# A two-layer decoder on one core: one layer normalisation in place of two, first-batch heads first, and folded centring in the second cross-attention

## Chip, cores and metric

The kernel runs on one core of a Trainium2 chip. The metric is the device time of one launch in microseconds (us): 979.11 us is the median of three runs of the kernel before (976.42 to 980.09).

## The reference

Eight batches (B) of 56 query tokens (Q) with 128 channels (C), and for each batch 1,500 context rows (S) of 96 channels (CC). Six blocks follow one another, each of the form `x = x + block(layernorm(x))`:

```
x = x + L0_attn (LN(x))            # linear attention and a gelu MLP
x = x + L0_xattn(LN(x), ctx)       # cross-attention, 16 heads, clipped scores
x = x + L0_ffn  (LN(x))            # quantised gate/up/down
x = x + L1_attn (LN(x))            # four gated recurrent (scan) layers with rmsnorm
x = x + L1_xattn(LN(x), ctx)       # cross-attention, 16 heads of 64
x = x + L1_ffn  (LN(x))            # quantised gate/up/down

def L1_xattn(x, ctx):
    xn = LN(x) * g_x + b_x                       # a second LN directly on the first
    cn = LN(ctx) * g_c + b_c                     # every context row is normalised too
    q, k, v = heads(xn @ Wq), heads(cn @ Wk), heads(cn @ Wv)
    return merge(softmax(q k^T / 8) v) @ Wo
```

Every LN subtracts the mean and divides by sqrt(variance + 1e-5).

## The kernel before

The program is written engine by engine, in an order fixed by hand; semaphores tie the engines together (`wait_ge`, `then_inc`). Channels lie on partitions, the 448 columns are batch times query.

**The second cross-attention** multiplies Wq Wk^T (KG) and Wv Wo (VO) out beforehand, per head, so that raw normalised context rows serve as keys and values. Before its loop come: the end of the scan layers; `norm(4)` and `norm(5)` (TensorE L628, ScalarE L1222, VectorE L1494), the two layer normalisations in a row, each a centring matmul, Square, a mean matmul, Ln, Exp and a multiplication; the gain and bias of the normalised rows (L1959); and `heads_q` (L769, L1260, L1571), in which TensorE makes the queries of one head for all eight batches at once (448 columns, two recorded passes because the data are fp32) and VectorE and ScalarE take turns copying them into QT. `attend1` (L909, L1331, L1740) starts with `first_rows`: for each of seven groups of 128 query rows of batch 0, three matmuls against all 1,500 keys, and a maximum over the row by VectorE (L1598); `key_sizes` (L1593) takes the largest key per channel. From these a shift per row is made (`flip_max` L828, `shift` L1618), written out and read back by SyncE's queue (L464 to L471), and used as an extra row of the queries.

Then eight batches of twelve steps run, one step for each 125 context rows. In step kt of batch b:

- TensorE: `scores` (L834, six matmuls of 448 columns), `values` of two steps before (L852, six), a `row_step` of batch b+1 (L814, two matmuls for row maxima; for kt 10 and 11 already of batch b+2), at kt 9 `flip_max` and `turn01`, at kt 4 `turn2` (transposes of context rows, L608).
- ScalarE: `main` (L1310), the exponentials twice, about 1.9 us; and at certain kt the copies and square roots of later batches.
- GpSimd: the low part of the exponentials (L598), 2.1 us a step.
- VectorE: `row_max` (L1607) for each row step, `final_max` and `shift` at kt 8 and 9, and the context's layer normalisation. For batch b+3, `c_sum` at kt 10 (L1723 and the small L1725) and `c_centre` at kt 11 (L1730, 1,152 elements a partition); for batch b+2, `c_squares` at kt 0 (L1734) and `c_scale` at kt 2 (L1738). ScalarE's part of it is one Square of the whole tile (L1302) and Ln and Exp (L1306, L1308).

`LATE` says which row step of which batch stands at which kt. Two row steps of batch 1 are made before the loop. A row step waits for the maximum of the row step before (`max_ready`).

```
LATE = {10: (2, 0), 11: (2, 1), **{i: (1, i + 2) for i in range(9)}}
...
                        scores(b, kt)
                        if kt == FLIP and b + 1 < B:
                            flip_max(b + 1)
                        if kt >= LAG:
                            values(b, kt - LAG)
...
                        if kt in LATE and b + LATE[kt][0] < B:
                            row_step(b + LATE[kt][0], LATE[kt][1])
```

The context of batches 0 and 1 is normalised earlier, inside the four **scan layers** (i = 0 to 3). Each layer ends with a chain of small steps of two halves of the columns; ScalarE's last of them, `inverse(1, 2 * i + 2)`, is followed by the gates of the next layer, which begin with an activation table load (L1421). At the ends of layers 1 and 3 stands ScalarE's Square of one batch, at that of layer 2 a `root`; VectorE's sums and centring stand at the same places, after `next_norm`.

**At the end of each cross-attention** (`finish`, L867 and L1700) the last batch is treated by itself: VectorE or ScalarE copies its sums, TensorE picks the denominators (L873, 14 one-column passes), VectorE inverts, TensorE spreads them (L879), VectorE multiplies (L1715); then the output projection runs over 16 heads with 448 columns each (L976 in the first, L1098 in the second). In the first cross-attention a guard against NaN is computed amid the heads (L975) and read by four short VectorE instructions (L1822 to L1825) before L1827 reads the projection.

Of the kernel before, what the change touches and what calls it, by code (L numbers as in the profile page):

```python
# [20 lines left out]
ALU = mybir.AluOpType  # L21
# [4 lines left out]
N = B * Q  # L26
# [5 lines left out]
H = 16  # L32
# [72 lines left out]
LATE = {10: (2, 0), 11: (2, 1), **{i: (1, i + 2) for i in range(9)}}  # L105
# [13 lines left out]
def decoder_kernel(nc, p, out):  # L119
    with ExitStack() as ctx:  # L120
# [41 lines left out]
        col_eps = sb("col_eps", [128, 1])  # L162
        col_clamp = sb("col_clamp", [128, 1])
# [168 lines left out]
        bias7 = plain("bias7", [NR, B, 128], "KG")  # L332
# [21 lines left out]
        def _(sp):  # L354
# [103 lines left out]
            sp.wait_ge(on("qt_copied0"), H // 2)  # L458
            sp.wait_ge(on("qt_copied1"), H // 2)
            sp.dma_start(bias1.rearrange("(a b) n -> a b n", a=1), QT[CC:CA, :, :]).then_inc(on("row_stored"), 16)  # L460
            sp.wait_ge(on("row_stored"), 16)
            sp.dma_start(bias7[:, :, :], bias1.rearrange("b (r c) -> r b c", r=NR)).then_inc(on("row_loaded"), 16)

            def shift_row(b):  # L464
# [4 lines left out]
                sp.wait_ge(on("row_stored"), 16 * (b + 2))  # L469
# [8 lines left out]

            shift_row(0)
            raw_context(2)  # L480
# [23 lines left out]
        def _(pool):  # L504
# [20 lines left out]
            link(pool.memset(col_eps[:, :], EPS))  # L525
            link(pool.memset(Ypad[:, :, :], 0.0))
# [75 lines left out]
        def _(pe):  # L602
# [166 lines left out]
            def heads_q(src):  # L769

                for h in range(H):
                    if h >= 4:
                        pe.wait_ge(on("qt_copied%d" % (h % 2)), (h - 4) // 2 + 1)
                    mm(bank(h % 4, N)[0:CA, :], KG[:, h, :], src, start=True, stop=True).then_inc(on("qt_made"), 1)
# [53 lines left out]
            def flip_max(n):  # L828
                pe.wait_ge(on("max1_final"), n + 1)
                pe.wait_ge(on("row_loaded"), 16)  # L830
                mm(bank(1, 128)[0:NR, :], MX[n % 2][:, 0:NR], negident[:, :], start=True, stop=False)
                mm(bank(1, 128)[0:NR, :], ident[0:NR, 0:NR], bias7[:, n, :], start=False, stop=True).then_inc(on("shift_made"), 1)

            def scores(b, kt):  # L834

                g = b * KT + kt
                if kt == 0:
                    pe.wait_ge(on("row_loaded"), 16 + 32 * (b + 1))
                    pe.wait_ge(on("q_split"), b + 1)
                    pe.wait_ge(on("ct_split"), 2 * b + 2)  # L840
# [40 lines left out]

            def attend0():
# [23 lines left out]
                for what in FINISH.values():  # L906
                    finish(0, B - 1, what)

            def attend1():  # L909
                pe.wait_ge(on("k_ones"), 3)  # L910
                for r in range(NR):
                    first_rows(r)
                flip_max(0)
                turn01(1)
                row_step(1, 0)
                row_step(1, 1)
                pe.wait_ge(on("k_ones"), 4)
                for b in range(B):
                    for kt in range(KT):
                        scores(b, kt)  # L920
                        if kt == FLIP and b + 1 < B:
# [7 lines left out]
                        if kt in LATE and b + LATE[kt][0] < B:  # L929
                            row_step(b + LATE[kt][0], LATE[kt][1])  # L930
# [4 lines left out]
                for what in FINISH.values():  # L935
                    finish(1, B - 1, what)
# [35 lines left out]
            for h in range(H):  # L972
                if h == H // 2:
                    pe.wait_ge(on("um_ready"), 2)
                    mm(bank(3, B), T2[0:CA, 0:128], um[:, :], start=True, stop=True).then_inc(on("guard_made"), 1)  # L975
# [1052 lines left out]
```

## Time and profile before

| | before |
|---|---|
| median of 3 runs | 979.11 us (976.42 to 980.09) |
| the profiled execution | 982.34 us |
| its span, first to last instruction | 980.6 us |
| mean granted TensorE clock | 0.886 of 2.4 GHz |
| TensorE busy | 810.0 us (83%) |
| VectorE busy | 663.4 us (68%) |
| ScalarE busy | 513.9 us (52%) |
| GpSimd busy | 245.2 us (25%) |
| last chain by engine | PE 61%, DVE 24%, ACT 7%, DMA 5%, issue 2% |

PE is TensorE's matmuls, PEld its weight loads, DVE VectorE, ACT ScalarE, POOL GpSimd, SP SyncE. A row of the timeline has start us, duration us, engine, line, operation, output<-input with partitions x elements, count, and in brackets the idle time before and what ended it. A row of stretches has from:to, its length, the busy us and (x instructions) of PE, PEld, DVE, ACT and POOL, then the granted TensorE clock (1.00 is 2.4 GHz, 0.50 is 1.2 GHz), the share of DMA time and GB/s. Matmuls follow each other sooner than their recorded durations say, because they are pipelined.

### The profile page before, as it was taken

The numbers are of one execution on the slowest core, as the hardware profiler recorded it, in microseconds if no ns is written. First come the engines' busy times: TensorE is split into PE (matmuls) and PEld (weight loads), VectorE is DVE, ScalarE is ACT, GpSimd is POOL, SyncE is SP. The second block draws the span as 40 slices with busy tenths as digits, with TensorE's granted clock in tenths as the row PEclk, the third lists the DMA queues.
The fourth block names the chain that finished last, engine by engine and source line by source line (L and its number), as shares of the span: only waits on it lengthen the run. The fifth ranks groups of instructions, "written<-read, shape, count | busy, mean of one in ns | idle before, by whom it ended". The sixth has DMA issues, their size and how long they took to land.

```text
span 980.6 us, 9843 instructions
## 1 busy us (share of the span) xinstructions
PE 810.0 (83%) x3476; PEld 569.4 (58%) x3476; DVE 663.4 (68%) x878; ACT 513.9 (52%) x812; POOL 245.2 (25%) x149
## 2 busy tenths in 40 slices
PE   5567999999999987467676675889999899999852
PEld 3345656555656544346566433767777677778621
DVE  2837889988999834725656536878879779671136
ACT  1342666666665602335666430767768677677302
POOL 4250000000000010000000100557566576677500
PEclk9575999999999986579988775799999999999975
DMA  5436345544551115010000000001011010000000
GB/s 141 107 71 134 85 113 114 135 101 97 124 125 41 30 32 193 18 30 1 0 1 0 0 3 24 21 5 43 2 43 42 3 43 18 3 20 21 1 0 10
DMA packets 48190, 48.93 MB, mean 50 GB/s; under 512 B 32102, under 2 KB 41774, under 8 KB 48140
## 3 DMA queue, kind: packets, MB, share of 16 engines
q1 hardware_dynamic: 42876, 45.71, 19.1%
q10 hardware_dynamic: 5265, 2.60, 1.1%
q8 instruction: 28, 0.46, 0.2%
q14 instruction: 21, 0.17, 0.1%
HBM read 28.67 MB, written 0.50 MB: 30 GB/s over the span
## 4 chain that ended last, share of the span: by engine, by line
PE 61%; DVE 24%; ACT 7%; DMA 5%; issue 2%; SPq 0%; ACTq 0%; POOLq 0%; POOL 0%; DVEq 0%
PE ps L716 11%; PE ps L863 10%; PE ps L800 4%; PE ps L680 4%; PE ps L608 3%; PE ps L702 3%; DMA scratch<-SH 3%; PE ps L848 3%; PE ps L847 3%; PE ps L849 3%; PE ps L1062 3%; DVE MXC L1607 2%; DVE MX L1634 2%; DVE raw L1730 2%; PE ps L1098 1%
## 5 line engine op out<-in xcount | busy, mean ns | idle before, releaser
L598 POOL TENSOR_TENSOR PL<-P,PH 125x896 fp32r<-125x896 f32 x96 | 207.8, 2168 | 155.8 <-ACT PH L1319 155.7
L716 PE MATMUL ps<-prob_room,CX 125*97 125x448 f32 (+1 forms) x384 | 177.0, 543 | 0.0
L1203 ACT ACTIVATE prob_room<-ps,col_top 125x448 f32<-125x448 f32 x192 | 119.7, 632 | 48.2 <-PE ps L702 48.2
L1676 DVE SCALAR_TENSOR_TENSOR prob_room<-prob_room 125x448 f32<-125x448 f32 x192 | 112.3, 618 | 23.7 <-ACT prob_room L1203 17.9
L1316 ACT ACTIVATE P<-ps,col_top 125x896 f32<-125x896 f32 x96 | 96.7, 1007 | 57.7 <-PE ps L849 56.9
L1634 DVE TENSOR_REDUCE MX<-ps 112x1 f32<-112x1500 f32 x64 | 109.3, 1712 | 15.4 <-PE ps L680 14.8
L702 PE MATMUL ps<-QS,KS 98*125 98x224 f32 x384 | 117.3, 388 | 1.0 <-DMA QS<-scratch 0.9
L1607 DVE TENSOR_REDUCE MXC<-ps 128x2 f32<-128x1000 f32 (+1 forms) x77 | 88.1, 1144 | 31.6 <-PE ps L800 31.6
L702 PEld LDWEIGHTS ps<-QS,KS 98*125 98x125 f32 x384 | 71.4, 191 | 58.1 <-issue 47.5
L1319 ACT ACTIVATE PH<-ps,col_top 125x896 fp32r<-125x896 f32 x96 | 96.0, 1000 | 0.0
L680 PE MATMUL ps<-KS,QS 96*112 96x500 f32 x192 | 71.2, 482 | 6.0 <-DVE MX L1634 6.0
L863 PE MATMUL ps<-PH,CXH 125*97 125x448 f32 x192 | 71.2, 371 | 1.5 <-POOL PL L598 1.5
L863 PE MATMUL ps<-PL,CXH 125*97 125x448 f32 x192 | 70.1, 365 | 0.0
L863 PE MATMUL ps<-PH,CXL 125*97 125x448 f32 x192 | 70.1, 365 | 0.0
L586 POOL MEMSET CTH<- 1x1500 f32 x2 | 2.6, 1343 | 263.7 <-PE ps L702 263.7
L800 PE MATMUL ps<-CTH,QH 97*128 97x500 f32 x126 | 46.8, 460 | 18.7 <-DVE MXC L1607 11.6
L847 PE MATMUL ps<-QH,CTH 97*125 97x448 f32 x144 | 54.3, 377 | 0.0
L848 PE MATMUL ps<-QL,CTH 97*125 97x448 f32 x144 | 53.9, 374 | 0.0
L849 PE MATMUL ps<-QH,CTL 97*125 97x448 f32 x144 | 53.8, 374 | 0.0
L716 PEld LDWEIGHTS ps<-prob_room,CX 125*97 125x97 f32 x384 | 52.7, 167 | 1.7 <-issue 1.7
L592 POOL MEMSET third<- 1x1500 f32 x1 | 1.3, 1342 | 207.2 <-PE ps L1083 207.2
L680 PEld LDWEIGHTS ps<-KS,QS 96*112 96x112 f32 x192 | 33.3, 184 | 33.2 <-issue 22.3
(365 smaller groups left out, 1461.4 us busy)
## 6 DMA issues: line engine op xcount, KB each, us to landing
KS<-KH SPq DMA_DIRECT2D x64, 187.5 KB, 3.7
RB<-scratch SPq DMA_DIRECT2D x14, 448.0 KB, 3.8
KS<-KL SPq DMA_DIRECT2D x32, 187.5 KB, 3.9
raw<-in_ctx_dram SPq DMA_DIRECT2D x8, 562.5 KB
CX<-in_ctx_dram SPq DMA_DIRECT2D x7, 562.5 KB
prob_room<-scratch SPq DMA_DIRECT2D x16, 224.0 KB, 3.2
wide_room<-in_L_attn_Whg_dram SPq DMA_DIRECT2D x4, 768.0 KB, 7.8
prob_room<-in_L_attn_Wo_dram SPq DMA_DIRECT2D x4, 384.0 KB, 9.5
```

The source lines that it names most:

```text
L598: pool.tensor_tensor(PL[g % 3][:, :, :], P1[g % 2][:, :, :], PH[g % 3][:, :, :].bitcast(F32), ALU.subtract).then_inc(on("p_split"), 1)
L680: last = mm(bank(at + c, 500)[0:GW, :], QS[n % 3][0:96, j, h:h + 2, :], KS[n % 2][j][0:96, 500 * c:500 * c + 500], start=True, stop=True)
L702: last = mm(dst[:, 4 * Q * m:4 * Q * m + 4 * Q], KS[b % 2][j][:, KP * kt:KP * kt + KP], QS[b % 3][:, j, :, :], start=True, stop=True)
L716: mm(bank(6 + half, n)[0:CA, :], CX0[b % 4][:, kt, :], P[:, i % PB, 0:n], start=(kt == 0), stop=(kt == KT - 1)).then_inc(on("p_used"), 1)
L800: return mm(bank(at, 500), QH[n % 3][:, 128 * r:128 * r + 128], CTH[n % 3][:, 500 * j:500 * j + 500], start=True, stop=True)
L863: last = mm(bank(6 + half, HALF)[0:CA, :], c[:, kt, :], pr[:, half, :], start=(kt == 0 and n == 0), stop=(kt == KT - 1 and n == len(parts) ...
L1203: fn(P[:, i % PB, 0:HALF], bank(3 + i % SB, HALF)[0:KP, :], ACT.Exp, bias=col_top[0:KP, 0:1]).then_inc(on("p_made"), 1)
L1316: fn(P1[g % 2][:, :, :], src, ACT.Exp, bias=col_top[0:KP, 0:1])
L1319: fn(PH[g % 3][:, :, :], src, ACT.Exp, bias=col_top[0:KP, 0:1]).then_inc(on("p_made"), 1)
L1607: red(dst, ps[:, 512 * first:512 * (first + w)].rearrange("p (t c) -> p t c", t=w)[:, :, 0:500], AX.X, ALU.max).then_inc(on("max_ready"), 1)
L1634: red(MX[n % 2][0:GW, g:g + 1], ps[0:GW, 512 * at:512 * at + 1536].rearrange("p (j c) -> p j c", j=3)[:, :, 0:500], AX.XY, ALU.max, negate ...
L1676: stt(P[:, i % PB, 0:HALF], P[:, i % PB, 0:HALF], TOP_EXP, LB[half][0:KP, :], ALU.min, ALU.max).then_inc(on("p_clipped"), 1)
```

## The change

Five parts, all of them in one diff:

- **One normalisation.** `norm(5)` goes. With v the variance, two layer normalisations are (x - mean) / sqrt(v (1 + eps) + eps^2), so `norm(4)` gets a scale and another bias and writes T1 directly.
- **First batch's heads and rows lead.** `heads_first` makes the queries of batch 0 for all 16 heads (56 columns each) into two banks, copied by one instruction each; `heads_rest` makes the other seven batches' (392 columns), nine heads between the groups of `first_rows` and seven after `flip_max(0)`, copied by ScalarE. The bias rows of batch 0 travel first. `key_sizes(0)` moves ahead of `norm(4)`, and the load of batch 2's context ahead of the queries' copies on SyncE's queue. The two row steps of batch 1 move from before the loop into its first steps.
- **Folded centring.** The context is no longer centred: the matrix that turns Wk and Wv (DG) contains the centring. VectorE keeps `c_sum` (without L1725) and `c_scale`; `c_centre` and `c_squares` go. ScalarE gets a small `mean` and, instead of one Square, twelve of 96 elements with the mean as bias and the sum as accumulated output.
- **Order of the loop.** Row step 10 stands ahead of `values` at kt 8; `ROOT`, `SCALE`, `ABS`, `SPLIT` and `NORMAL` move.
- **The others fill the gaps at the ends.** The output projection of batches 0 to 6 runs while the last batch is finished (`last_batch`), and that of the last batch (56 columns) after it. In the first cross-attention the guard moves behind it.

```diff
-SQUARES, ROOT, SCALE, SUM, CENTRE, SQUARE = 0, 1, 2, 10, 11, 11
-HIGH, LOW, SIZES, CAST, SPLIT, NORMAL = 3, 4, 5, 5, 6, 7
-COPY, ABS, INVERSE = 1, 1, 4
+SUM, MEAN, ROOT, SCALE = 10, 10, 4, 6
+SQUARES = {11: (3, 0), 0: (2, 3), 1: (2, 6), 2: (2, 9)}
+HIGH, LOW, SIZES, CAST, ABS, SPLIT, NORMAL = 3, 4, 5, 5, 6, 9, 11
+COPY, INVERSE = 1, 4
...
-LATE = {10: (2, 0), 11: (2, 1), **{i: (1, i + 2) for i in range(9)}}
+EARLY = {8: (1, 10)}
+LATE = {10: (2, 0), 11: (2, 1), **{i: (1, i + 2) for i in range(8)}}
+EARLY0 = {0: (1, 0), 1: (1, 1), 3: (1, 4), 8: (1, 10)}
+LATE0 = {1: (1, 2), 2: (1, 3), 3: (1, 5), 10: (2, 0), 11: (2, 1), **{i: (1, i + 2) for i in range(4, 8)}}
...
+            def heads_first(src):
+
+                pe.wait_ge(on("ct_split"), 2)
                 for h in range(H):
+                    last = mm(bank(6 + h // 8, Q, Q * (h % 8))[0:CA, :], KG[:, h, :], src[:, 0:Q], start=True, stop=True)
+                    if h % 8 == 7:
+                        last.then_inc(on("qt_made"), 1)
+            def heads_rest(h, src):
+                pe.wait_ge(on("qt_copied%d" % (h % 2 if h < 2 else 1)), 1 if h < 2 else h)
+                mm(bank(6 + h % 2, N - Q)[0:CA, :], KG[:, h, :], src[:, Q:N], start=True, stop=True).then_inc(on("qt_made"), 1)
...
+            def out_heads(l, b0, b1, heads):
+                w = b1 - b0
+                for h in heads:
+                    last = mm(bank(5, Q * w, Q * b0), VO[l][:, h, :], QT[:, b0:b1, Q * h:Q * h + Q], start=(h == 0), stop=(h == H - 1))
+                return last
+            def last_batch(l):
+                pe.wait_ge(on("u_normal"), B * (l + 1) - 1)
+                out_heads(l, 0, B - 1, range(3))
+                finish(l, B - 1, "den")
+                out_heads(l, 0, B - 1, range(3, 6))
+                finish(l, B - 1, "spread")
+                out_heads(l, 0, B - 1, range(6, H))
...
+                ahead = [0, 2, 3, 5, 6, 8, 9]
                 for r in range(NR):
                     first_rows(r)
+                    for h in range(ahead[r - 1] if r else 0, ahead[r]):
+                        heads_rest(h, src)
                 flip_max(0)
+                for h in range(ahead[-1], H):
+                    heads_rest(h, src)
                 turn01(1)
-                row_step(1, 0)
-                row_step(1, 1)
...
             norm(4, X[:, :])
-            norm(5, Y[:, :])
...
-            def square(b, k, low):
-                act.wait_ge(on("c_centred"), b + 1)
-                fn(csq(low), CRAW[k], ACT.Square).then_inc(on("c_square"), 1)
+            def mean(b):
+                act.wait_ge(on("c_summed"), b + 1)
+                fn(cst[:, 2, :], cst[:, 0, :], ACT.Copy, scale=-1.0 / CC).then_inc(on("c_mean"), 1)
+            def squares3(b, t0):
+                act.wait_ge(on("c_mean"), b + 1)
+                for t in range(t0, t0 + 3):
+                    fn(csq(b)[:, t, :], CRAW[b % 2][:, t, :], ACT.Square, bias=cst[:, 2, t:t + 1], accum_out=cst[:, 1, t:t + 1]).then_inc(on("c_square"), 1)
...
                 inverse(1, 2 * i + 2)
-                if i in (1, 3):
-                    square(i // 2, i // 2, i // 2)
-                if i == 2:
+                if i in (0, 2):
+                    mean(i // 2)
+                    squares3(i // 2, 0)
+                    squares3(i // 2, 3)
+                else:
+                    squares3(i // 2, 6)
+                    squares3(i // 2, 9)
+                if i == 1:
                     root(0)
...
             def c_sum(b, k):
-                red(cst[:, 1, :], cx, AX.X, ALU.add).then_inc(on("c_steps"), 1)
-                ts(cst[:, 0, :], cst[:, 1, :], 1.0 / CC, None, ALU.mult).then_inc(on("c_steps"), 1)
-            def c_centre(b, k):
-                tt(cx, cx, cst[:, 0, :].unsqueeze(2).to_broadcast([KP, KT, CC]), ALU.subtract).then_inc(on("c_centred"), 1)
-            def c_squares(b, low):
-                red(cst[:, 1, :], csq(low), AX.X, ALU.add).then_inc(on("c_var"), 1)
+                if b:
+                    dve.wait_ge(on("c_mean"), b)
+                red(cst[:, 0, :], CRAW[k], AX.X, ALU.add).then_inc(on("c_summed"), 1)
...
-            ts(DG[:, 0:CC], ident[0:CC, 0:CC], vec("L1_xattn_g_c")[0:CC, :], None, ALU.mult).then_inc(on("dg_ready"), 1)
+            ts(DG[:, 0:CC], ident[0:CC, 0:CC], 1.0 / CC, vec("L1_xattn_g_c")[0:CC, :], ALU.subtract, ALU.mult).then_inc(on("dg_ready"), 1)
...
-            norm(4, Y[:, :]).then_inc(on("ln_in"), 1)
-            c_scale(1, 1)
-            link(norm(5, T1[:, :]))
+            dve.wait_ge(on("k_ones"), 3)
+            key_sizes(0)
+            link(norm(4, T1[:, :]))
             ts(T1[:, :], T1[:, :], vec("L1_xattn_g_x"), vec("L1_xattn_b_x"), ALU.mult, ALU.add).then_inc(on("yx_ready"), 1)
-            heads_q()
+            heads_first()
+            c_scale(1, 1)
```

## Rows read from the trace of the kernel before

**Rows 1.** Two turns of the second attention's loop, busy time by stretch.
```profile
805.27:845.28 40.01, 37.16 (x189) 30.12 (x189) 33.39 (x30) 28.35 (x33) 26.13 (x12) 1.00 0.05 13
...
845.28:882.74 37.46, 36.77 (x189) 30.28 (x189) 22.57 (x24) 26.20 (x29) 25.79 (x12) 1.00 0.05 14
```

**Rows 2.** Waits of TensorE from 645 to 685 us: in total, times, longest.
```profile
PE ps L800 <- DVE MXC L1607: 2.2, 2, 1.2
...
PE ps L831 <- DVE MX L1616: 0.7, 1, 0.7
```

**Rows 3.** Chain that ended last: a score matmul in the loop, a gate instruction.
```profile
661.66 0.20 PE ps L847
...
466.71 0.34 ACT PN L1422
```

**Rows 4.** Timeline 682 to 702 us, VectorE.
```profile
693.73 3.24 DVE L1730 TENSOR_TENSOR raw<-raw,cst 125x1152 f32<-125x1152 f32 x1
```

**Rows 5.** Timeline 556 to 622 us, from the last layer normalisation to the loop.
```profile
561.38 0.62 DVE L1496 TENSOR_TENSOR Y<-ps,RS 128x448 f32<-128x448 f32 x1 [2.29 <-ACT RS L1229]
...
568.38 0.51 DVE L1959 TENSOR_SCALAR T<-T,vcols 128x448 f32<-128x448 f32 x1
...
568.95 13.65 PE L774 MATMUL ps<-T,KG 128*97 128x448 f32 x32 [2.54 <-DVE T L1959]
...
583.28 0.95 ACT L1290 ACTIVATE QH<-wide_room 97x896 fp32r<-97x896 f32 x1
...
588.65 8.70 DVE L1598 TENSOR_REDUCE MX<-ps 128x1 f32<-128x1500 f32 x5
...
620.06 0.57 PE L847 MATMUL ps<-QH,CTH 97*125 97x448 f32 x1
```

**Rows 6.** Busy time and granted clock of stretches named in the text.
```profile
38.10:41.90 3.80, 3.67 (x16) 3.49 (x16) 1.71 (x2) 0.00 (x0) 0.00 (x0) 0.50 0.99 223
...
474.30:476.90 2.60, 2.52 (x12) 2.17 (x12) 1.72 (x2) 1.46 (x2) 0.00 (x0) 1.00 0.00 0
...
532.10:537.10 5.00, 4.85 (x12) 3.88 (x12) 1.72 (x3) 1.54 (x2) 0.00 (x0) 0.50 0.00 0
...
584.00:600.00 16.00, 10.38 (x30) 5.57 (x30) 14.07 (x11) 1.91 (x3) 0.00 (x0) 0.54 0.01 2
...
923.50:925.30 1.80, 1.72 (x14) 1.64 (x14) 0.00 (x0) 0.00 (x0) 0.00 (x0) 1.00 0.00 0
...
934.00:943.00 9.00, 9.00 (x26) 4.53 (x24) 0.00 (x0) 0.00 (x0) 0.00 (x0) 1.00 0.00 0
```

**Rows 7.** Timelines of the scan layers: ends of layers and their centring work.
```profile
464.97 1.28 ACT L1421 ACT_TABLE_LOAD   x1
...
465.71 1.34 DVE L1723 TENSOR_REDUCE cst<-raw 125x12 f32<-125x1152 f32 x1
...
492.23 1.15 ACT L1302 ACTIVATE CX<-raw 125x1152 f32<-125x1152 f32 x1
...
522.84 1.28 ACT L1421 ACT_TABLE_LOAD   x1
...
524.42 1.35 DVE L1723 TENSOR_REDUCE cst<-raw 125x12 f32<-125x1152 f32 x1
```

**Rows 8.** Timelines of the two attentions' ends.
```profile
361.25 0.23 DVE L1822 TENSOR_SCALAR alt<-ps,vcols 128x8 f32<-128x8 f32 x1 [5.13 <-PE ps L975]
...
922.46 0.37 PE L863 MATMUL ps<-PL,CXH 125*97 125x448 f32 x1
...
925.56 2.18 PE L879 MATMUL ps<-ident,DN 128*97 128x128 f32 x14 [0.30 <-DVE DN L1712]
...
928.93 14.59 PE L1098 MATMUL ps<-wide_room,VO 97*128 97x448 f32 x32 [1.19 <-DVE wide_room L1715]
```

**Rows 9.** Groups of ScalarE instructions, 441 to 556 us.
```profile
L1306 ACT ACTIVATE cst<-cst,col_eps 125x12 f32<-125x12 f32 x1 | 0.3, 287 | 0.0
...
L1412 ACT ACTIVATE RS<-LG,col_rms 128x224 f32<-128x224 f32 x16 | 7.7, 482 | 0.5
```

More of the change, by code:

```diff
@@ L919, in attend1 @@
                     for kt in range(KT):
+                        early, late = row_steps(b)
                         scores(b, kt)
+                        if kt in early and b + 1 < B:
+                            row_step(b + 1, early[kt][1])
                         if kt == FLIP and b + 1 < B:
@@ L934, in attend1 @@
                     values(B - 1, kt)
-                for what in FINISH.values():
-                    finish(1, B - 1, what)
+                last_batch(1)
             pe.wait_ge(on("ln_in"), 2)
@@ L971, in _ @@
             mm(bank(4, B), row_den[:, :], nacc[:, :], start=True, stop=True)
[L972 to L975, printed above, removed]
-                last = mm(bank(2, N), VO[0][:, h, :], QT[:, :, Q * h:Q * h + Q], start=(h == 0), stop=(h == H - 1))
-            last.then_inc(on("xo_made"), 1)
+            out_heads(0, B - 1, B, range(H)).then_inc(on("xo_made"), 1)
+            pe.wait_ge(on("um_ready"), 2)
+            mm(bank(3, B), T2[0:CA, 0:128], um[:, :], start=True, stop=True).then_inc(on("guard_made"), 1)
             def peak(n):
@@ L1333, in attend1 @@
                 sizes(0)
+                heads_rest()
                 q_cast(1)
                 turned_high(1, 0, 0)
-                square(2, 0, 2)
+                mean(2)
+                squares3(2, 0)
                 for b in range(B):
@@ L1353, in attend1 @@
                                 turned_high(b + 2, 0, 0)
-                        if b + 3 < B and kt == SQUARE:
-                            square(b + 3, (b + 3) % 2, b + 3)
+                        if b + 3 < B and kt == MEAN:
+                            mean(b + 3)
+                        if kt in SQUARES and b + SQUARES[kt][0] < B:
+                            squares3(b + SQUARES[kt][0], SQUARES[kt][1])
             norm(1)
@@ L1743, in attend1 @@
                 dve.wait_ge(on("k_ones"), 3)
-                first_max(0)
-                key_sizes(0)
-                for r in range(1, NR):
+                for r in range(NR):
                     first_max(r)
@@ L1783, in attend1 @@
                                 shift(b + 1)
+                        if b + 2 < B and kt == SPLIT:
+                            q_low1(b + 2)
                         if b and kt == NORMAL:
```

129 lines of the change are left out of this document (58 added, 71 removed).

## The prediction

> **What bounds the kernel now.** I read the chain that ended last first: TensorE has 61% of it, so a gain must empty TensorE's gaps, shorten its work, or shorten a serial stretch. Then busy time by stretch, which shows four places that the change touches.
>
> The loop of the second cross-attention. Five turns of twelve steps take 40.0 us each, the sixth, which sums and centres no later batch, 37.5 [rows 1]; TensorE is busy 37.2 and 36.8 of them. Its waits say why: 2.2 us a turn for VectorE's row maxima (L1607), 0.7 us for the final maximum (L1616) [rows 2]. A score matmul follows the next after 0.20 us [rows 3], so twelve of them and two row matmuls make a step of about 2.9 us, and nothing else holds it. VectorE is late at kt 10 and 11, because the centring stands between two row maxima and takes 3.24 us there [rows 4], beside GpSimd's subtraction.
>
> The way into the loop. The second normalisation lies between the end of the first one's product, 562.00, and 568.38; the heads run from 568.95 to 582.6, and the cast of the queries starts at 583.28; eight reductions of 1.74 us (seven row maxima and the key sizes) follow; the scores of step 2, from which the loop runs evenly, start at 620.06 [rows 5]. TensorE's clock is at its lower level for most of the row maxima, 0.54 [rows 6].
>
> The scan layers. ScalarE's table load at 464.97 starts as soon as its last inverse root ends, and the chain runs through it: whatever ScalarE does there is paid in full [rows 7].
>
> The ends of both attentions. From the last value matmul to the end of the projection the second takes 922.8 to 943.5, and of that the 32 passes of L1098 14.6 [rows 8].
>
> **The change, part by part.**
>
> *One normalisation.* 568.34 - 562.00 = 6.3 us go. The new scale and bias are operands of an existing Ln. `key_sizes(0)` moves into VectorE's wait ahead of the product (2.29 us idle at 561.38 [rows 5], it needs 1.7): nothing; without that cover it would cost 1.7. SyncE's earlier load of batch 2 waits for nothing that comes later.
>
> *Heads of batch 0.* 32 passes of 56 columns in place of 32 of 448. Nearest rows: 16 passes of 56 columns over 128 weight columns take 3.67 us at clock 0.50 (0.23 each), 14 of one column 1.72 at 1.00 (0.12) [rows 6]. With 97 weight columns in proportion, 0.18 and 0.09; some 4 us at the lower clock and the rest at the upper make 4.9 (bounds 2.9 and 5.8). With 0.8 for latency and the last copy 5.7, where 583.28 - 568.95 = 14.3 stood [rows 5]: 8.6 gained.
>
> The Trainium skill (TensorE: Matmul & The Clock Gate, LDWEIGHTS) gives a weight load as its columns over 1.2 GHz, whatever the clock; by that a pass of 97 columns would take 0.08 us even cold, the heads 2.6 and the kernel 2.3 us less. The 0.23 at clock 0.50 against 0.12 at 1.00 speaks otherwise, and I go by it.
>
> *From the cast to step 2.* Before: 620.06 - 583.28 = 36.8. After: cast and first three matmuls 2.1, seven maxima at 1.74 (12.2), final 0.4, shift matmuls 0.9, seven remaining heads at 0.66 (4.6; 24 weight loads, and so 24 passes of 448 columns, in 9.0 us at the upper clock [rows 6], two passes a head, scaled to 392 columns), transposes 0.9: 21.1. Then the high and low parts of the keys 2.2, with the scores of step 0 beside; a row step 0.45; scores of step 1 beside its maximum 1.2; a row step 0.45, its maximum 1.2, a row step 0.45; hand-overs 0.2: scores of step 2 at 27.3. The shift row's trip through SyncE's queue (two hops, put at 4 us) hides behind the seven heads; the nine others hide behind the maxima, as three row matmuls and one and a half heads are 1.7 us at the upper clock. One more row step falls into the loop, 0.45. Gain 36.8 - 27.3 - 0.5 = 9.0. If VectorE is late, step 1's second row step waits next.
>
> *Loop.* Without centring a turn should fall to the sixth one's 37.5: 5 x 2.55 = 12.7 us. Row step 10 ahead of the values removes the wait of 0.7 in seven turns: 4.9. VectorE loses three instructions (the centring, L1725, the sum of squares) and gets nothing; `q_low1` at kt 9 falls into its wait for ScalarE's copy, `NORMAL` at kt 11 into the one ahead of the row maximum: nothing, but each 1.9 us if row steps come sooner.
>
> *Twelve squares.* No row shows an accumulating ScalarE instruction. Ln with a bias column takes 0.29 us for 12 elements, Exp with one 0.48 for 224 [rows 9]: 0.36 for 96. Gates with a bias column follow each other after 0.34 at 224 elements [rows 3], so 0.22 at 96 is the low bound if they overlap; 0.36 plus a read of 0.21, as a tiny instruction takes, 0.57 the high one. I take 0.38, near the unoverlapped duration. In the loop ScalarE's backlog from kt 11 to kt 5 is 7 x 1.92 of exponentials, 12 squares and 4.3 of other work against 20.7 of TensorE and a tolerance of 1.6 from the lag of two steps: TensorE waits 12p - 4.5 us a turn at a price p, about 0.1 here. I put 0.3 in all. Loop: 17.3 gained.
>
> The skill (ScalarE: Activation LUTs, What ACT_TABLE_LOAD costs) gives 280 ns + 0.833 ns an element with a pointer bias, 93 ns of it overlapped: 0.27 a square. By that the kernel would be 2 us faster than I say; what the accumulated output adds no run here shows.
>
> *Scan layers.* Here the change costs. Layer 0: ScalarE now waits for VectorE's sum, which ends at 467.05, 2.1 after the load began; mean 0.2, six squares 2.3: 4.6. Layer 1: six squares and a root (2.8) for the Square of 1.15: 1.7. Layer 2: the sum ends at 525.77, mean 0.2, squares 2.3, where the load began at 522.84: 5.5 [rows 7]. Layer 3's lie beside TensorE's last products: nothing. 11.8. A longer gap also lowers TensorE's clock for the recurrent product: twelve passes take 2.52 us at 1.00 and 4.85 at 0.50 [rows 6]; layer 1 loses that, layer 2 was half low: 2.0. Together 13.8 lost.
>
> *Ends.* Second attention: 16 heads at 0.65 (10.5), denominators 1.7, spread 1.5 at the full clock (2.18 was recorded), last batch 32 x 0.12 (3.8): 17.5, to 940.4 in place of 943.5: 3.1. First attention: the same, less the guard and its four VectorE instructions, hidden until now and the first of them 0.23 us [rows 8], say 1.3 in all: 1.8. Gained 4.9.
>
> **Sum.** 6.3 + 8.6 + 9.0 + 17.3 + 4.9 - 13.8 = 32.3. The profiled execution (982.34, span 980.6) would be 950.0, span 948.3. It lies 3.2 above the median of 979.11, which becomes 946.8. A measurement of this kernel can tell about 0.5%, 4.9 us, from no change.
>
> **Rivals.**
>
> *ScalarE is full in the loop.* At p = 0.57 each turn waits 2.3 us (11.7) and the scan layers lose 3.4 more: gain 17, 962. For it: seven steps in a row are near full. Against: ScalarE is busy 28.4 of 40 now [rows 1].
>
> *The low clock stays.* If 56-column passes don't raise the clock, nine heads and the row matmuls take 3.6 us a row against 1.74, and the seven others double: 13 to 14 lost, 960. For it: 0.54 there now. Against: the 448-column heads raised it after 3 us.
>
> *The loop's waits move.* VectorE's maxima at kt 9 to 11 are late for another reason (`q_low1`, `NORMAL`): the 12.7 stay away, 959.
>
> *The change does less harm than it says:* the scan layers' wait is absorbed by gates that weren't ready. 13.8 come back: 933. Against: the chain [rows 7].
>
> *Slower.* ScalarE's accumulation forces the engine to drain. The kernel's gain is 39.4 - 18p - 5(12p - 4.5) for p over 0.375: nothing at 0.79, and slower by over 0.5% from p = 0.86. At p = 1.0, 995. Only the absent row speaks for it.
>
> **Chances.** Forecast 0.62, ScalarE full 0.12, low clock 0.07, moved waits 0.12, less harm 0.03, slower or nil 0.04. Forecast's own bounds: p = 0.22 gives 3.1 more, quick heads 2.0, no lost clock 2.0: down to 940. The range reaches to ScalarE full: 940 to 962. All cases but the last are faster by over 4.9 us: 0.94; within 0.02; slower 0.04.
>
> **What would show it.** One normalisation in the timeline; 32 short passes in 5 us; scores of step 2 some 24 us sooner after the last normalisation; turns of 36.8 us with no wait for L1607 or L1616; squares of 0.3 to 0.4 us; table loads 4.6, 1.7 and 5.5 us later after layers 0, 1 and 2; projections of the last batch in 4 us. I am wrong if turns stay above 38.5, if squares cost over 0.5, or if the scan layers take no longer.

## The result, and the profile after

The changed kernel takes 954.93 us, the median of four runs (953.76 to 955.49); the kernel before, beside it on the same chip, 979.06 (976.42 to 980.09). The ratio is 0.9756, 95% interval 0.9735 to 0.9777: 24.1 us less, where the prediction said 32.3 (946.8 us, range 940 to 962). The profiled execution took 955.49 with a span of 953.8; against the profiled one of before, span 980.6, it gains 26.8. That profiled execution lay 3.2 above its median and this one lies 0.6 above its own, so 2.7 of the 8.2 us that are missing from the forecast come from the pair of executions, and 5.5 from the kernel.

The page of the changed kernel, its busy times, TensorE's clock in 40 slices, and the engines of the last chain:

```profile
PE 801.0 (84%) x3568; PEld 577.2 (61%) x3568; DVE 611.3 (64%) x846; ACT 543.8 (57%) x1010; POOL 246.2 (26%) x150
...
PEclk9676999999999996679987777799999999999975
...
PE 66%; DVE 19%; ACT 8%; DMA 4%; issue 2%; POOL 1%; ACTq 0%; POOLq 0%; SPq 0%; DVEq 0%
```

VectorE lost 52 us of work and 5 points of the chain, ScalarE got 30 us more. TensorE's clock reads 7 in the five slices from 500 to 620 us, where both attention loops read 9; before, the slices of these stages read 8, 7, 7, 5 and 7. Where the 26.8 us come from, stage by stage, each length read between the same two instructions of both traces (the cast is ScalarE's copy of the queries of batch 0 to QH; a flip is TensorE's `flip_max`, one for each batch):

| stage | before | after | gain | forecast |
|---|---|---|---|---|
| first attention's last value matmul to the next centring | 23.3 | 20.8 | +2.5 | +1.8 |
| from there to the last inverse root of scan layer 0 | 95.4 | 94.3 | +1.1 | 0 |
| scan layers, from there to the end stage | 89.4 | 103.4 | -14.0 | -13.8 |
| the normalisation(s) | 14.6 | 8.2 | +6.4 | +6.3 |
| heads of batch 0, to the cast of the queries | 14.3 | 6.1 | +8.2 | +8.6 |
| cast to the scores of step 2 | 36.8 | 32.2 | +4.6 | +9.5 |
| scores of step 2 to batch 1's flip | 24.2 | 25.7 | -1.5 | -0.5 |
| from there to the last value matmuls | 278.2 | 261.7 | +16.5 | +17.3, all turns |
| from there to the last instruction | 58.1 | 55.0 | +3.1 | +3.1 |
| all ahead of the first row | | | -0.1 | 0 |

The two stages behind the cast miss 5.9 of what was forecast. No other is off by more than 1.1.

**The loop.** A turn by stretch (columns as in [rows 1]), and TensorE's waits from 645 to 900 us, which answer to [rows 2]:

```profile
637.10:674.00 36.90, 36.83 (x190) 30.32 (x190) 24.74 (x26) 31.58 (x56) 26.24 (x13) 1.00 0.10 29
```

```profile
PE ps L892 <- POOL PL L621: 1.5, 2, 1.0
```

40.0 has become 36.9, and the waits for VectorE's maxima (10.8 us for the row maxima and 4.2 for the final ones in the same stretch of before) are gone. TensorE is busy 36.8 of 36.9: nothing is left to win here but its own work. The forecast turn was 36.8.

**The scan layers.** ScalarE's timeline after layers 0, 1 and 2, which answers to [rows 7]:

```profile
460.98 0.48 ACT L1468 ACTIVATE RS<-LG,col_rms 128x224 f32<-128x224 f32 x1
463.61 0.21 ACT L1348 ACTIVATE cst<-cst 125x12 f32<-125x12 f32 x1 [2.14 <-DVE cst L1783]
463.85 0.37 ACT L1354 ACTIVATE CX<-raw,cst 125x96 f32<-125x96 f32 x1
464.13 0.19 ACT L1354 ACTIVATION_READ_ACCUMULATOR CX<-raw,cst 125x1 f32 x1
464.22 0.36 ACT L1354 ACTIVATE CX<-raw,cst 125x96 f32<-125x96 f32 x1
...
498.42 1.28 ACT L1477 ACT_TABLE_LOAD   x1
...
526.96 0.48 ACT L1468 ACTIVATE RS<-LG,col_rms 128x224 f32<-128x224 f32 x1
530.86 0.21 ACT L1348 ACTIVATE cst<-cst 125x12 f32<-125x12 f32 x1 [3.42 <-DVE cst L1783]
```

ScalarE idles 2.14 and 3.42 us for VectorE's sum, then squares at a pitch of 0.36 us (463.85 to 464.22), and only then loads the table. From the end of its inverse root to the load it takes 4.7, 2.8 and 5.9 us, where before it was 0.0, 1.1 and 0.5: 4.7 + 1.7 + 5.4 = 11.8, the forecast to the tenth. The other 2.2 go with TensorE's clock: its recurrent product after the wait takes 4.63 us in layer 1, where it took 2.54 before. That product, and the granted clock of the three layers:

```profile
475.45 4.63 PE L1107 MATMUL ps<-PO,prob_room 128*128 128x224 f32 x12 [7.79 <-DVE PO L1944]
```

```profile
461.00:498.00 37.00, 24.81 (x105) 21.99 (x104) 16.73 (x31) 21.71 (x65) 0.00 (x0) 0.86 0.00 1
498.00:533.00 35.00, 25.18 (x107) 22.29 (x106) 17.41 (x30) 19.07 (x52) 0.00 (x0) 0.85 0.00 0
533.00:565.00 32.00, 15.94 (x53) 12.42 (x52) 15.02 (x29) 19.49 (x55) 0.00 (x0) 0.73 0.00 1
```

**The way into the loop.** TensorE's timeline from the normalisation to the first row matmuls, then to the second row step; and the granted clock of three stretches:

```profile
567.40 1.45 PE L654 MATMUL ps<-X,center 128*128 128x448 f32 x2
...
573.05 5.48 PE L796 MATMUL ps<-T,KG 128*97 128x56 f32 x32 [2.54 <-DVE T L1996]
580.29 1.17 PE L829 MATMUL ps<-CTH,QH 97*128 97x500 f32 x2 [1.77 <-ACT QH L1336]
...
605.38 0.70 PE L829 MATMUL ps<-CTH,QH 97*128 97x500 f32 x2 [1.76 <-DVE CTL L1645]
...
610.39 1.20 PE L829 MATMUL ps<-CTH,QH 97*128 97x500 f32 x2 [1.29 <-DVE MXC L1666]
```

```profile
573.00:587.00 14.00, 12.19 (x48) 9.62 (x49) 5.98 (x7) 3.33 (x5) 0.00 (x0) 0.55 0.05 13
587.00:606.00 19.00, 15.68 (x67) 8.56 (x66) 12.85 (x13) 10.77 (x24) 0.00 (x0) 1.00 0.02 5
606.00:616.00 10.00, 8.71 (x24) 6.73 (x23) 3.74 (x4) 7.28 (x20) 4.35 (x3) 0.50 0.00 0
```

One normalisation stands where two stood, and 32 short passes where 32 long ones stood. They run at the lower clock (0.50 from 573.1 to 578.5) and take 5.48 us, where 4.9 was forecast. At 606, after gaps of 1.76 and before one of 1.29 us, the clock falls to 0.50 once more and stays there for ten microseconds, in which a score pass takes 0.57 us, not 0.37. The forecast had the full clock from the first row maxima on.

### The profile page after: what moved, and what is told of

Read it like the earlier page. It is cut to its first block, busy times and chain, and to the rows that moved or that the text cites. A ratio compares the mean times of both kernels' runs of the same rounds, so it can differ in the third digit from the quotient of the medians.

```text
span 953.8 us, 10206 instructions
## 1 busy us (share of the span) xinstructions
PE 801.0 (84%) x3568; PEld 577.2 (61%) x3568; DVE 611.3 (64%) x846; ACT 543.8 (57%) x1010; POOL 246.2 (26%) x150
## 4 chain that ended last, share of the span: by engine, by line
PE 66%; DVE 19%; ACT 8%; DMA 4%; issue 2%; POOL 1%; ACTq 0%; POOLq 0%; SPq 0%; DVEq 0%
PE ps L892 12%; PE ps L739 11%; PE ps L829 5%; PE ps L876 4%; PE ps L877 4%; PE ps L878 4%; PE ps L631 4%; PE ps L703 4%; DMA scratch<-SH 3%; PE ps L725 3%; PE ps L914 3%; PE ps L1107 3%; DVE MX L1693 2%; DVE prob_room L1735 1%; DVE MXC L1666 1%
## 5 line engine op out<-in xcount | busy, mean ns | idle before, releaser
L1735 DVE SCALAR_TENSOR_TENSOR prob_room<-prob_room 125x448 f32<-125x448 f32 x192 | 112.3, 618 | 23.6 <-ACT prob_room L1245 16.1
L1107 PE MATMUL ps<-PO,prob_room 128*128 128x224 f32 x96 | 31.0, 497 | 24.3 <-DVE PO L1944 24.3
```

The source lines that it names most:

```text
L1735: stt(P[:, i % PB, 0:HALF], P[:, i % PB, 0:HALF], TOP_EXP, LB[half][0:KP, :], ALU.min, ALU.max).then_inc(on("p_clipped"), 1)
```

## Experiments

Theory: the change does what the terms say; what is missing in the front is TensorE's clock; what the scan layers lose is ScalarE's new work in the path. Rivals: the front is bound by VectorE and ScalarE; part of the gain belongs to another edit than the one it was booked on. Times of different calls are compared by their ratios to the kernel before (the changed kernel: 0.9756), times 980 us.

| run | median us | ratio, interval | against the changed kernel |
|---|---|---|---|
| e1 sums early | 942.25 | 0.9608 [0.9592, 0.9625] | -14.5 |
| e2 squares in slots | 933.77 | 0.9515 [0.9496, 0.9534] | -23.6 |
| e3 filled front | 949.25 | 0.9685 [0.9662, 0.9708] | -7.0 |
| e4 = e2 + e3 | 929.39 | 0.9478 [0.9459, 0.9497] | -27.2 |
| e5 centring back | 977.86 | 0.9980 [0.9964, 0.9997] | +22.0 |
| e6 step 10 late | 957.60 | 0.9777 [0.9754, 0.9800] | +2.1 |
| e7 ends back | 957.20 | 0.9784 [0.9755, 0.9813] | +2.7 |
| e8 squares twice | 976.89 | 0.9977 [0.9957, 0.9998] | +21.7 |
| e9 = e5 + e6 | 980.56 | 1.0015 [0.9999, 1.0031] | +25.4 |
| e10 filled scan | 949.39 | 0.9694 [0.9669, 0.9719] | -6.1 |
| e11 = e4 + e10 | 926.16 | 0.9466 [0.9443, 0.9488] | -28.4 |
| e12 whole loop back | 972.48 | 0.9934 [0.9912, 0.9956] | +17.4 |

### e1: VectorE's sums early

```
+            c_sum(0, 0)
             for i in range(L):
...
-                if i in (0, 2):
-                    c_sum(i // 2, i // 2)
+                if i == 1:
+                    c_sum(1, 1)
```

> VectorE's sum of batch 0 goes ahead of scan layer 0 and that of batch 1 to the end of layer 1, so that ScalarE no longer waits for them between two layers; its 48 squares stay where they are. Theory (the scan layers lose ScalarE's wait and its squares on the path, about 2.1 us of wait in front of the first squares and 2.5 to 2.9 us before the third stage): 4 to 5 us faster than the changed kernel, 950 to 951 us. Rival (the path there is set by the squares and the table alone, VectorE's sum is hidden): 954 to 956 us, as the changed kernel.

Measured: 942.25 us, a gain almost three times the one expected. The scan layers took 93.9 us in place of 103.4, and the way from the heads to batch 1's flip 60.9 in place of 64.0. ScalarE now goes from its inverse root straight to the squares, and the recurrent product follows an idle time of 5.52 us, not 7.79:

```profile
461.62 0.48 ACT L1468 ACTIVATE RS<-LG,col_rms 128x224 f32<-128x224 f32 x1
462.24 0.37 ACT L1354 ACTIVATE CX<-raw,cst 125x96 f32<-125x96 f32 x1
```

```profile
473.83 4.08 PE L1107 MATMUL ps<-PO,prob_room 128*128 128x224 f32 x12 [5.52 <-DVE PO L1944]
```

The waits themselves were 5.6 us (2.14 and 3.42). The remaining 3.9 us of the scan layers go with TensorE's clock, which reads 0.95, 0.84 and 0.88 in the three layers, not 0.86, 0.85 and 0.73. So do the 3.2 of the front, whose code is the same: after the same gap of 1.77 us its score passes still take 0.37.

```profile
596.60 0.69 PE L829 MATMUL ps<-CTH,QH 97*128 97x500 f32 x2 [1.77 <-DVE CTL L1645]
597.13 0.37 PE L876 MATMUL ps<-QH,CTH 97*125 97x448 f32 x1
```

```profile
597.00:605.00 8.00, 6.59 (x31) 5.09 (x30) 4.67 (x5) 7.65 (x21) 4.62 (x3) 1.00 0.00 0
```

So this gap is not followed by the lower clock each time. What else decides isn't settled by these runs.

### e2: the squares in ScalarE's idle slots

```
                 act.preload_act_table_set(EXP_LN_SET)
+                if i % 2 == 0:
+                    mean(i // 2)
+                squares3(i // 2, 6 * (i % 2))
                 squares(0, 2 * i + 1)
+                squares3(i // 2, 6 * (i % 2) + 3)
                 inverse(0, 2 * i + 1)
```

`root(0)` goes behind the last line for i = 1, the squares at the ends of the layers go, and the sums stand as in e1.

> As the run before, and ScalarE's means and squares of batches 0 and 1 moved in threes into its idle slots of the scan layers, so that nothing of the folded centring stands between two layers. Theory (all 14.0 us that the two traces show as lost in the scan layers are this work on the path): 12 to 14 us faster than the changed kernel, 941 to 943 us. Rival (half of it is TensorE's lower clock there, which stays with the lighter work): 5 to 8 us faster, 947 to 950 us. Rival (the squares in the slots delay the layers' own squares): no faster than the run before, 950 us or more.

933.77 us, more than any theory gave: the scan layers took 83.3, 20.1 less than in the changed kernel and 6.2 less than before the change. The product after layer 0, and the clock of the three layers:

```profile
472.48 2.54 PE L1107 MATMUL ps<-PO,prob_room 128*128 128x224 f32 x12 [3.13 <-DVE PO L1941]
```

```profile
463.00:490.00 27.00, 19.47 (x88) 17.06 (x87) 14.65 (x28) 18.74 (x52) 0.00 (x0) 0.94 0.01 1
490.00:516.00 26.00, 18.43 (x91) 16.30 (x90) 15.91 (x29) 19.07 (x53) 0.00 (x0) 1.00 0.00 0
516.00:546.00 30.00, 19.51 (x82) 16.74 (x81) 17.09 (x32) 20.26 (x53) 0.00 (x0) 0.89 0.00 1
```

Idle time before the product and its length go 7.79 and 4.63, 5.52 and 4.08, 3.13 and 2.54 us in the changed kernel, e1 and e2. A microsecond for which ScalarE holds this chain costs more than itself: in e1, 5.6 us less of it gave 9.5. The loss of 14.0 came from this work on the path, and all of it was avoidable.

### e3 and e4: TensorE's gaps in the front filled

```
+            def fill(n, at):
+                for _ in range(n):
+                    mm(bank(at, 224), center[:, :], X[:, 0:224], start=True, stop=True)
...
                 pe.wait_ge(on("k_ones"), 3)
+                fill(2, 2)
...
                         scores(b, kt)
+                        if b == 0 and kt == 0:
+                            pe.wait_ge(on("qt_copied1"), 1 + H)
+                            fill(4, 6)
...
+                        if b == 0 and kt == 1:
+                            fill(3, 7)
...
             norm(4, X[:, :])
+            fill(3, 2)
```

> Twelve extra matmuls of 224 columns, whose results nobody uses, fill TensorE's idle gaps between the second layer normalisation and the second scores: three after the normalisation, two ahead of the heads, four and three behind the first two scores. Theory (the front lost about 5.6 us to the lower granted clock that follows TensorE's short gaps, since the scores of batch 0 ran at 0.37 us a pass in place of 0.20): granted clock 0.95 or more between 584 and 620 us, 3 to 5 us faster than the changed kernel, 950 to 952 us. Rival (the front is set by VectorE's maxima and ScalarE's copies, TensorE only follows them): 955 us, or up to 958 with the added passes on the path.

> The two edits together: squares in the idle slots of the scan layers, and extra matmuls in TensorE's gaps. Theory (two separate losses of 13 and 4 us, that add up): 937 to 940 us, which beats both kernels. Rival (they overlap, or the extra matmuls bring nothing): 941 to 944 us.

By the medians both came out as the clock theory says or better. In e3 the stretches that answer to 587 to 616 of the changed kernel stand at the full clock, the second of them where 0.50 stood:

```profile
590.00:608.00 18.00, 16.19 (x70) 9.39 (x70) 11.86 (x13) 10.33 (x23) 0.00 (x0) 1.00 0.02 5
608.00:616.00 8.00, 7.74 (x37) 6.08 (x35) 4.67 (x5) 7.66 (x23) 4.93 (x3) 1.00 0.00 0
```

From the heads to the flip e3 needs 59.3 us in place of 64.0: 4.7 gained, 1.1 in the heads, 1.4 up to step 2 and 2.2 behind it. The last two lie in the stages that missed 5.9, so 3.6 of these came back. The median gained 7.0, 2.3 more than this stretch of the trace shows. The stretch from 576 to 590 still had only 0.63, though TensorE was busy for 13.8 of its 14 us there; no run changes that. e4 gained 3.6 over e2 by the medians and 4.1 from the heads to the flip (57.7 us against 61.8), so most of what the trace of e3 shows stays beside e2.

### e5, e6, e9 and e12: the loop, taken apart

e5 puts VectorE's three instructions of the centring back for batches 2 to 7, with one wide Square (the first pair of lines below, and the functions of before); e6 puts step 10 back (the second pair); e9 does both; e12 also moves two instructions of VectorE back (the third):

```
-SUM, MEAN, ROOT, SCALE = 10, 10, 4, 6
+SUM, CENTRE, SQUARE, ROOT, SCALE = 10, 11, 11, 1, 2
...
-EARLY = {8: (1, 10)}
+EARLY = {}
...
-HIGH, LOW, SIZES, CAST, ABS, SPLIT, NORMAL = 3, 4, 5, 5, 6, 9, 11
+HIGH, LOW, SIZES, CAST, ABS, SPLIT, NORMAL = 3, 4, 5, 5, 6, 6, 7
```

> In the loop of the second attention the centring goes back to VectorE (sum, scaling, subtraction, one wide square on ScalarE, sum of the squares); batches 0 and 1, the row step, the heads and the ends stay as changed. Theory (VectorE's 3.24 us on the way of the last row step and the waits around it are worth 12.7 us in the six turns that have a next batch to centre, the prediction's term): 12 to 14 us slower than the changed kernel, 967 to 969 us. Rival (once step 10 stands ahead of the values, its cover holds and the centring is hidden): 955 to 958 us.

> Row step 10 of the next batch goes back behind the values, and nothing else. Theory (the flip then waits for VectorE's maximum about 0.7 us in each of seven turns, the prediction's 4.9 us): 959 to 961 us. Rival (without the centring VectorE is idle when the step arrives, and the wait is shorter than before): 955 to 957 us.

> Both edits of the loop undone together: the centring on VectorE for batches 2 to 7 and row step 10 behind the values, everything else as changed. The centring alone cost 20.4 us of span between the first flip and the last values, the row step alone 4.0, though both together gave 16.5 in the two traces. Theory (they hang together: row step 10 ahead of the values asks for VectorE's maximum just when the centring holds it, so the early step makes the centring dearer): turns of 40.0 us, the loop 278 us, the kernel at 970 to 973 us, faster than with the centring alone. Rival (the costs add, and the trace of before hid something else): turns of 41 us or more, 280 us or more, 978 to 982 us.

> As the run with both edits of the loop undone, whose turns were 42.65 us where the kernel before has 40.07, and VectorE's two moved instructions back as well: the low part of the queries from step 9 to step 6, the multiplication by the inverse denominators (NORMAL) from step 11 to step 7. The loop is then that of the kernel before but for ScalarE's key sizes. Theory (in steps 9 to 11 the two stand in VectorE's queue right at the centring, 1.07 and 1.08 us, and each late maximum stops TensorE; that is the 2.6 us a turn between 42.65 and 40.07): turns of 40.0 to 40.2 us, loop 278 us, the kernel at 969 to 972 us. Rival (the difference is ScalarE's key sizes at step 6 or the new order in TensorE): turns stay at 42 us or more, 978 us or more.

| | turn, us | from first flip to last values | TensorE's waits in 645 to 900 |
|---|---|---|---|
| changed | 36.9 | 261.7 | 1.5 |
| e6 | 37.4 | 265.7 | 4.7 |
| e5 | 40.5, the first 39.5, the fifth 43.6 | 282.1 | 14.7 |
| e9 | 42.65, the first 40.1 | 288.6 | 18.9 |
| e12 | 40.07 | 278.2 | 14.9 (to 880) |
| before | 40.07 | 278.2 | 15.0 |

e5 missed by 8 us: both theories had too little. e6's 0.5 us a turn is near the 0.7 expected, though the medians, 2.1 apart, hardly tell it from nothing. e9 refuted its theory: together the two were slower still. VectorE's timeline of e9 at steps 10 to 12, its second row the centring of 3.22 us, its third one that the theory had left out:

```profile
684.76 1.19 DVE L1670 TENSOR_REDUCE MXC<-ps 128x2 f32<-128x1000 f32 x1
685.87 3.22 DVE L1796 TENSOR_TENSOR raw<-raw,cst 125x1152 f32<-125x1152 f32 x1
689.01 1.08 DVE L1847 TENSOR_TENSOR wide_room<-UBroom,RB 97x896 f32<-97x896 f32 x1
690.01 1.19 DVE L1670 TENSOR_REDUCE MXC<-ps 128x2 f32<-128x1000 f32 x1
```

The multiplication by the inverse denominators, which the change moves from step 7 to step 11, stands between the centring and the maximum that TensorE waits for, and the low part of the queries, moved from step 6 to step 9, ahead of both. e12 moves the two back, and its turns are those of before to a hundredth. Its waits over the same turns as e5's and e9's:

```profile
PE ps L829 <- DVE MXC L1670: 10.7, 10, 1.2
PE ps L860 <- DVE MX L1679: 4.2, 6, 0.7
```

against 14.7 us for the row maxima, at most 2.2 each, in e5 and e9. Of the 2.6 us a turn of e9 only 1.0 is this longer wait. The rest is TensorE's clock, which stays at 1.00 in the turns of e12 and of before and falls behind the wait of 2.1 us in e9. TensorE is busy 38.8 us of a turn there, not 37.2. In e5, which has waits of the same length in four turns, that happened in the fifth alone. A turn of e9, a stretch of it behind the wait, and e5's fifth turn:

```profile
676.50:719.16 42.66, 38.84 (x188) 31.28 (x188) 31.15 (x30) 28.50 (x33) 26.61 (x13) 0.96 0.10 26
692.00:696.00 4.00, 4.00 (x14) 3.21 (x14) 2.77 (x4) 2.40 (x5) 2.89 (x2) 0.64 0.00 0
```

```profile
801.10:844.70 43.60, 40.37 (x189) 32.51 (x188) 31.28 (x30) 28.50 (x32) 25.80 (x13) 0.92 0.03 11
```

So the loop's 16.5 us are two gains, and TensorE's waits keep them apart. The wait for the final maximum, 4.2 us, is there wherever step 10 is late (before, e6, e9, e12) and gone where it is early; alone it is worth 4.0 (e6). The waits for the row maxima are there wherever VectorE centres, and the other 12.5 (before against e6, which keeps the change's other moves) come from taking the centring away. The moves of the change are free only because it is gone: with it there, they cost 2.6 us a turn in four turns, wait and clock together.

### e7: the heads of seven batches behind the last division again

```
-                out_heads(l, 0, B - 1, range(3))
                 finish(l, B - 1, "den")
-                out_heads(l, 0, B - 1, range(3, 6))
                 finish(l, B - 1, "spread")
-                out_heads(l, 0, B - 1, range(6, H))
...
-            out_heads(1, B - 1, B, range(H)).then_inc(on("xo_made"), 1)
+            out_heads(1, 0, B, range(H)).then_inc(on("xo_made"), 1)
```

> The head matmuls of the first seven batches go back behind the last normalisation in both attentions. Theory (they are hidden behind the last batch's division and spreading, 2.5 us in the first end and 3.6 us in the second by the two traces): 6 us slower than the changed kernel, 960 to 962 us. Rival (a part is TensorE's clock at the end of the last loop, the same in both orders): 957 to 959 us.

By the medians 2.7 us, half of what was expected, and the intervals of the two kernels overlap. In the second attention the stage from the last value matmuls to the end is 3.1 us longer (58.1 against 55.0), as forecast. In the first attention it is 20.6 against 20.8: nothing gained. TensorE of e7 and of the changed kernel there:

```profile
346.89 1.72 PE L902 MATMUL ps<-pick_den,prob_room 97*128 97x1 f32 x14 [0.69 <-ACT prob_room L1233]
348.91 1.77 PE L908 MATMUL ps<-ident,DN 128*97 128x128 f32 x14 [0.30 <-DVE DN L1768]
351.87 0.39 PE L1015 MATMUL ps<-nacc,row_den 97*128 97x8 f32 x2 [1.19 <-DVE wide_room L1771]
352.11 6.26 PE L914 MATMUL ps<-wide_room,VO 97*128 97x448 f32 x16
```

```profile
353.19 6.75 PE L914 MATMUL ps<-wide_room,VO 97*128 97x392 f32 x20
```

The gaps that the new order fills come to 2.2 us (0.69, 0.30 and 1.19), and it pays them back with a second round of 32 passes (3.6 us) and with the guard behind the heads. The 2.5 that the two traces showed go with the clock: before, the first 16 passes took 8.12 us (granted clock 0.74 from 352 to 361), in e7, with the same order, 6.26 (1.00 from 352 to 359).

### e8: the squares of the loop done twice

```
+                if b > 1:
+                    for t in range(t0, t0 + 3):
+                        fn(csq(b)[:, (t + 6) % KT, :], ..., accum_out=cst[:, 4, t:t + 1])
```

> Each accumulating square of batches 2 to 7 is done twice, the second result unused, which adds 12 squares of about 0.36 us, 4.3 us of ScalarE, to each of six turns. The prediction's formula for ScalarE's stall per turn is 12 p - 4.5 with p the price of all squares of one group: at p = 0.72 it gives 4.1 us a turn. Theory of the formula: 20 to 25 us slower than the changed kernel, 975 to 980 us. Rival (ScalarE is busy 31.6 of 36.9 us in a turn, so 4.3 us more fit and only the odd wait comes of it): 955 to 960 us.

976.89 us; turns of 40.7, 3.86 longer. The formula 12p - 4.5 gives 4.1 at p = 0.72. A turn by stretch, and what TensorE waited for:

```profile
678.90:719.60 40.70, 37.83 (x190) 29.92 (x190) 25.79 (x27) 35.61 (x80) 26.00 (x13) 1.00 0.10 27
```

```profile
PE ps L892 <- POOL PL L621: 8.8, 15, 0.7
PE ps L829 <- DVE CTL L1649: 3.1, 3, 1.0
PE ps L829 <- DVE third L1649: 2.0, 2, 1.0
```

ScalarE appears in none of the names, but the chain that ended last over this turn shows it: ScalarE's exponential (L1375) has 12.4% of it and the squares (L1356 and L1358) 20.0%, where in a turn of the changed kernel no instruction of ScalarE is in the chain. So ScalarE is late, GpSimd and VectorE behind it, and TensorE waits for those. A piece of that chain, time, duration and instruction:

```profile
687.06 1.00 ACT PH L1375
688.22 0.91 ACT CSQ L1356 x5
```

By the mean share (31.6 of 36.9 busy) the added 4.3 us should have fitted. They did not, as the formula's backlog has it: the squares stand where the exponentials nearly fill the engine. At the measured 0.36 the formula gives -0.2, so by it the changed kernel is 0.2 us a turn from a stall.

### e10 and e11: TensorE's gaps in the scan layers filled

```
                 gates(1, i, tiles)
+                spare(6, 7)
                 gru(0, i)
+                spare(3, 1)
                 sums(0, 2 * i + 1)
                 gru(1, i)
+                spare(1, 1)
                 sums(0, 2 * i + 2)
                 sums(1, 2 * i + 1)
+                spare(2, 1)
```

> The changed kernel with twelve extra matmuls of 224 columns a scan layer, whose results nobody uses, in TensorE's gaps (six ahead of each first half's recurrent product, three, one and two ahead of later waits). Nothing of ScalarE's work moves. Theory (about 4 us of the scan layers' loss is the granted clock, 0.73 to 0.86 there, because the waits for ScalarE leave TensorE idle): clock 0.95 or more in the layers, 4 to 8 us faster, 948 to 952 us. Rival (the clock there is a consequence that costs little, or the extra matmuls delay the products that wait): 954 to 958 us.

> Squares in the idle slots, extra matmuls in the front and in the scan layers together. Theory (the layers then stand at the full clock all the way, where without the extra matmuls the last two had 0.89 to 1.00): 1 to 3 us below the version without the scan layers' extra matmuls, 926 to 929 us. Rival (the clock is full already and the extra passes only delay): 929 to 932 us.

e10 gained 6.1 by the medians, 3.3 in the scan layers of its trace (the clock rose to 0.89, 0.95 and 0.79, less than expected: with the six passes ahead of it TensorE still idles 5.52 us before the recurrent product of layer 1). In e11 that idle time is 0.87 us, and the layers stand at the full clock:

```profile
460.00:486.00 26.00, 22.92 (x115) 20.78 (x114) 14.69 (x28) 19.27 (x53) 0.00 (x0) 1.00 0.01 1
486.00:512.00 26.00, 22.95 (x114) 20.82 (x113) 15.92 (x29) 19.07 (x53) 0.00 (x0) 1.00 0.00 1
512.00:540.00 28.00, 21.67 (x108) 19.47 (x108) 17.09 (x32) 20.30 (x53) 0.00 (x0) 1.00 0.00 1
```

Against e4 that is 3.9 us in the layers, 1 to 3 by the medians (0.9466 against 0.9478; the intervals overlap). e11 is the best version: 926.16 us, 53 less than before and 28 less than the changed kernel.

## Why the prediction was right, and where it was off

The forecast case happened and the range held it; the gain was 8 us too high. No run undoes the one normalisation or the order of the heads: these two terms are read from the traces alone, the others from runs too.

- *One normalisation*, 6.3: 6.4.
- *Heads of batch 0*, 8.6: 8.2. The clock was at its lower level for all 32 passes. In e1, where 24 of them ran at the upper one (2.2 us, clock 0.94) and the rest at the lower, they took 3.8 us in place of 5.5. Both lie inside the bounds of 2.9 and 5.8.
- *From the cast to step 2*, 9.5 before the row step that falls into the loop: 4.6, and another 1.0 lost behind it. This is the term that was mis-sized. The step that failed is "as three row matmuls and one and a half heads are 1.7 us at the upper clock": the clock was 0.55 up to 587 us, so the maxima waited 1.1 us for TensorE, and it fell to 0.50 again at 606. e3, which only fills TensorE's idle time, gave 3.6 of the 5.9 back, and 1.1 in the heads. Small things make most of the remainder: the first maximum started 2.8 after the cast began, not 2.1, and the seven heads took 5.4 us, not 4.6, at the full clock.
- *Loop*, 12.7 + 4.9 - 0.3 = 17.3: 16.5 from the first flip on, turns of 36.9 for 36.8. e12 shows that all of it comes and goes with the loop's edits, and e6 splits it: 12.5 for the centring, where 12.4 was forecast with the squares' stall, and 4.0 for step 10, not 4.9. "Nothing" for the moved `q_low1` and `NORMAL` was right only beside the removed centring (e9 against e12: 10.4 us).
- *Twelve squares*, p = 0.38: a pitch of 0.36. The formula for ScalarE's stall held at a doubled price (e8). The estimate of 0.27 that the prediction made from the Trainium skill (ScalarE: Activation LUTs, What ACT_TABLE_LOAD costs) does not hold for the pitch of this instruction. Its formula for the duration fits, as the trace has 0.36 to 0.37 for the square, but each is followed by a read of its accumulator of 0.19, and the next square starts 0.09 after that read does.
- *Scan layers*, -13.8: -14.0, of it 11.8 ScalarE and 2.2 clock. Both sizes were right here, but e1 shows how much hangs on the wait: without 5.6 us of it, 9.5 came back.
- *Ends*, 4.9: 5.6 by the two traces. The second attention's 3.1 stands (e7). The first one's 1.8 is refuted: the order brought nothing there (e7: 20.6 against 20.8), and the 2.5 of the traces went with the clock. That this term came out near its forecast is luck.
- Of the two rules weighed, the trace spoke against the one on weight loads again: 32 passes with 97 weight columns took 5.48 us at the lower clock and 3.77 where part of them ran at the upper. The estimate from the Trainium skill (TensorE: Matmul & The Clock Gate, LDWEIGHTS) was 2.6 at either.

The rival "low clock stays" was half true: it stayed for the first maxima and came back at 606, but from 587 to 606, under the 392-column heads and the row matmuls, it read 1.00. "ScalarE is full" lies, by the formula, at 0.2 us a turn from happening. The rest didn't happen.

## What to carry to other kernels

A stall on one engine is priced twice when TensorE idles behind it: once as the wait and once as the slower passes that follow. 5.6 us of waits cost 9.5 in the scan layers, and filling idle TensorE with unused matmuls, or moving ScalarE's work into its own slots, gave back 28 us of a 955 us kernel. Work folded into another engine is free in a loop and dear in a serial chain; the same squares cost nothing in six turns of the loop and, with the waits and the clock behind them, 14 us in three layers, so place them by the chain and not by the engine's share. And when several edits are made together, undo them one at a time and in pairs: the two moved instructions of VectorE were free with the centring gone and cost 2.6 us a turn with it there.

## What the runs showed that was not expected

- A stretch of identical code differs between profiles, and its clock with it. Between the first attention and the end of scan layer 0 neither e3 nor e7 changes anything, yet the second table load of layer 0 starts at 449.1 us in e3, 444.1 in the changed kernel and 441.3 in e7, from starts (the centring matmul behind the first attention) within 0.6 us. The granted clock from 367 to 441 us is 0.62, 0.72 and 0.75 in that order. So a stage that no edit touches should be read in each trace before a difference of some microseconds is given to an edit; the +1.1 of the second stage can be of this kind.
- The same gap of 1.76 us was followed by score passes of 0.57 us in the changed kernel and 0.37 in e1. In the loop, waits of 2.1 to 2.2 us were followed by a fall of the clock in all four turns of e9 that have such a wait and in one of the four of e5.
- ScalarE's accumulated output is a separate instruction in the trace, 0.19 us, of which 0.1 lies beside the next square.
